# Four gated recurrences: the high products of n are split around the low products of r

**Trace summary.** How to read it: one execution, slowest core, us unless ns; L and a number is a source line. 1 busy time by engine, 2 the same in 40 slices (tenths; PEclk the granted TensorE clock), 3 DMA queues, 4 the chain that set the end, 5 groups by cost and what they waited for, 6 DMA issues and landing times.

```text
span 9005.2 us, 287443 instructions
## 1 busy us (share of the span) xinstructions
PE 7291.8 (81%) x110034; PEld 5949.2 (66%) x110034; DVE 5978.2 (66%) x21650; ACT 4065.4 (45%) x15092; POOL 2600.5 (29%) x2573
## 2 busy tenths in 40 slices
PE   8999999999999967777777777777777777777777
PEld 6777777777777755666565666656666666666666
DVE  5777767677777746666666666666666666666666
ACT  2333333333333325555555555555555555555554
POOL 5656666666656630000000000002221222222222
PEclk9999999999999975555555555555555555555555
DMA  0111111111111110000000000001111111111111
GB/s 17 17 17 17 22 27 17 17 17 17 17 17 17 21 22 17 16 16 17 16 16 16 17 16 16 16 22 46 48 48 47 48 48 48 48 48 48 46 47 49
DMA packets 481105, 246.65 MB, mean 27 GB/s; under 512 B 317407, under 2 KB 451423, under 8 KB 479169
## 3 DMA queue, kind: packets, MB, share of 16 engines
q1 hardware_dynamic: 480804, 242.66, 11.3%
HBM read 143.48 MB, written 99.09 MB: 27 GB/s over the span
## 4 chain that ended last, share of the span: by engine, by line
PE 27%; DVE 16%; ACT 15%; issue 4%; ACTq 0%; POOL 0%; DMA 0%; DVEq 0%; SPq 0%; POOLq 0%
PE ps_rz L1084 8%; DVE new L1022 7%; DVE h_hi L1024 6%; ACT cand L964 5%; PE ps_rz L1088 5%; PE ps_rz L1086 5%; ACT z L959 5%; PE ps_ns L1088 2%; ACT zc L961 2%; PE ps_ns L1086 2%; PE ps_ns L1084 2%; DVE state L1026 2%; PE ps_g L1111 1%; ACT zsig L975 1%; ACT hsig L971 1%
## 5 line engine op out<-in xcount | busy, mean ns | idle before, releaser
L1084 PE MATMUL ps_rz<-h_hi,wh_hi 97*128 97x16 f16 x18432 | 1586.3, 177 | 1386.7 <-DVE h_hi L1024 1362.7
L1084 PEld LDWEIGHTS ps_rz<-h_hi,wh_hi 97*128 97x128 f16 x18432 | 1215.8, 104 | 1984.5 <-DVE h_hi L1024 1984.5
L267 POOL TENSOR_TENSOR p_lo<-prob,p_hi 128x512 fp32r<-128x512 f32 (+1 forms) x1440 | 1747.2, 1215 | 1076.9 <-DVE p_hi L443 1062.1
L323 ACT ACTIVATE prob<-ps_st 128x512 f32<-128x512 f32 (+1 forms) x1440 | 798.0, 554 | 1670.0 <-PE ps_st L602 1551.3
L1086 PE MATMUL ps_rz<-h_hi,wh_lo 97*128 97x16 f16 x18432 | 1539.3, 174 | 0.0
L443 DVE CAST p_hi<-prob 128x512 fp32r<-128x512 f32 (+1 forms) x1440 | 909.5, 633 | 837.4 <-ACT prob L323 831.2
L946 ACT ACTIVATE hist<-state 96x64 f32<-96x64 f32 x2304 | 735.5, 319 | 1476.6 <-DVE state L1026 1476.6
L1011 DVE TENSOR_TENSOR t<-ps_ns,r 96x64 f32<-96x64 f32 x2304 | 507.3, 220 | 1332.5 <-ACT r L956 1332.5
L1086 PEld LDWEIGHTS ps_rz<-h_hi,wh_lo 97*128 97x128 f16 x18432 | 1242.6, 105 | 0.0
L1088 PE MATMUL ps_rz<-h_lo,wh_hi 96*128 96x16 f16 x18432 | 1173.2, 174 | 48.4 <-DVE h_lo L1028 48.4
L908 POOL TENSOR_TENSOR hsum<-h_fw,h_rv 96x256 f32<-96x256 f32 x288 | 201.6, 717 | 2730.0 <-DMA res<-x_scratch 2730.0
(11 more groups left out here) (159 smaller groups left out, 19245.9 us busy)
## 6 DMA issues: line engine op xcount, KB each, us to landing
state_scratch<-hist SPq DMA_DIRECT2D x288, 192.0 KB, 2.1
xw<-xhat_scratch SPq DMA_DIRECT2D x288, 96.0 KB, 1.9
h_fw<-state_scratch SPq DMA_DIRECT2D x144, 192.0 KB, 2.8
h_rv<-state_scratch SPq DMA_DIRECT2D x144, 192.0 KB, 2.7
xT_raw<-in_xT SPq DMA_DIRECT2D x16, 864.0 KB, 16.7
x_raw<-in_x SPq DMA_DIRECT2D x16, 864.0 KB, 8.8
x_scratch<-x SPq DMA_DIRECT2D x16, 864.0 KB, 5.6
xhat_scratch<-xhT SPq DMA_DIRECT2D x16, 864.0 KB, 16.4
```

Of the source, the lines that this page charges most:

```text
L267: pool.tensor_tensor(p_lo[:, q, 0:w], prob[:, q, 0:w], p_hi[:, q, 0:w].bitcast(F32), ALU.subtract).then_inc(sem("p_lo_done"), 1)
L323: act.activation(prob[:, g % PB, 0:w], ps_st[g % 2][:, 0:w], ACT.Exp).then_inc(sem("exp_done"), 1)
L1084: pe.matmul(out, wh_hi[:, w, :], h_hi[c][:, cols], start=(g == 2 and k == 0), stop=False, skip_group_check=True)
```

**Starting point.**

| | before |
|---|---|
| median of three executions | 9008.56 us (9008.41 to 9010.81) |
| the profiled execution, its own time | 9007.09 us |
| its span in the profile | 9005.2 us |
| recurrence, first and last product with h_lo | 3375.2 and 8974.0 us |
| busy over the span: PE, DVE, ACT | 81%, 66%, 45% |
| granted TensorE clock, 4500 to 8900 us | 0.50 of full speed |
| weight loads of L1088 that waited for h_lo, 3900 to 9005 us | 140 times, 61.2 us in all, 0.4 us the longest |
| VectorE waiting for r at L1011, same stretch | 1934 times, 1174.7 us in all |
| ScalarE waiting for L1014 at cand (L964), same stretch | 142 times, 75.4 us in all |
| first weight loads of two steps in a row | 6002.84 and 6005.14 us |
| ScalarE's zsig activations of the gate branch | 144 windows, two in a row, 0.81 us |

**Task.**

```python
gh = hprev @ whh.T + bhh
r = jax.nn.sigmoid(gxt[:, :h] + gh[:, :h])
z = jax.nn.sigmoid(gxt[:, h:2 * h] + gh[:, h:2 * h])
n = jnp.tanh(gxt[:, 2 * h:] + r * gh[:, 2 * h:])
hn = (1.0 - z) * n + z * hprev
```

**Change tried.** In each step TensorE issued all hi products of r (8 matmuls), all hi products of n (8), then the lo products of r (4) and of n (4). Now it issues n's hi products of slots 0 and 1 (4 matmuls) before the wait for `h_lo`, and those of slots 2 and 3 (4) behind r's lo products. The number of matmuls is the same.

```diff
+EARLY_SLOTS = 2
...
-            def product(c, f, j, g, part, stop=False):
-
-                for k in range(DK):
+            def product(c, f, j, g, part, slots=range(DK)):
+
+                for k in slots:
...
                 reached(pe, sem(f"h_hi_done{c}"), s)
                 product(c, f, j, 0, "hi")
-                product(c, f, j, 2, "hi")
+                product(c, f, j, 2, "hi", range(EARLY_SLOTS))
                 reached(pe, sem(f"h_lo_done{c}"), s)
                 product(c, f, j, 0, "lo").then_inc(sem(f"r_ready{c}"), 1)
+                product(c, f, j, 2, "hi", range(EARLY_SLOTS, DK))
                 product(c, f, j, 2, "lo").then_inc(sem(f"n_ready{c}"), 1)
                 product(c, f, j, 1, "hi")
                 product(c, f, j, 1, "lo").then_inc(sem(f"z_ready{c}"), 1)
```

**Predicted.** The recurrence's closed chain was taken to bound the kernel, with the completion of r's products deciding. About 2020 steps x 0.03 us = 61 us off 9008.6 us; predicted 8945 us, range 8910 to 8995 us.

**Effect.** About level: a run takes 0.13% more time than it did.

| | before | after |
|---|---|---|
| median of 22 executions | 9009.26 us (9006.18 to 9017.21) | 9021.3 us (9018.92 to 9028.56) |
| ratio after / before | | 1.0013, 95% interval 1.0007 to 1.0019 |
| span of the profiled execution | 9005.2 us | 9018.1 us |
| first h_hi of the recurrence | 3376.7 us | 3383.0 us |
| first to last h_hi | 5598.9 us | 5605.5 us |

The kernel became 12.0 us slower, where 64 us of gain had been forecast. The spans of the two traces differ by 12.9 us. In them the recurrence itself is 6.6 us longer; the other 6.3 us lie ahead of it, in the attention stage, whose code the change does not touch.

A forecast was written before the change was run, and what follows sets the result against it.

The forecast's parts named there:

- The step that failed: In the recurrence's steps: n's products end later, but r's activation takes its time in between; no size was given.
- nothing is gained there: In 140 recurrence steps where h_lo was already waited for, the change was to gain nothing.
- The steps in which ScalarE's gate activations hold up r: 144 steps of the recurrence, in which the change was to gain nothing.
- The count of steps: About 2020 recurrence steps, left after setting aside 140 and 144, each gaining 0.03 us: 61 us.
- The strongest way to a slower kernel: In the recurrence, tanh waits for zc's end, so z's 0.07 us delay sets cand: 9150 us at most; slower 0.10.

**Why the prediction was wrong.**

Forecast: 8945 us, 64 us faster, by r's products being complete 0.035 us earlier and 0.03 us gained in each of 2020 steps. Measured: 9021.3 us, 12.0 us slower.

**What set the outcome.** VectorE's t1, the product of r and n's state products, needs both r's activation and n's products; TensorE raises the semaphore n_ready with the last of these. The change made r 0.037 us earlier (1.015 to 0.978 us after h_hi, the state's high part) and n's last product 0.069 us later (0.866 to 0.935). t1 cannot start before 0.108 us after that product, 0.935 + 0.108 = 1.043 us, where it started at 1.048 before. So 0.005 of 0.037 us were left. The changed kernel with n_ready alone raised four matmuls earlier, r's and z's completion unmoved, took 8962.4 us; the kernel before with n alone made late took 9074.09 us, beside 9011.24 us as it was. Both show that n_ready sets t1.

**The step that failed** is the sentence that n's products end later, "but r's activation takes its time in between". It set n aside without a number. Before the change t1 started 0.182 us after n's last product, which looks like much room; but 0.108 of it is the way from that product to t1, so the room was 0.074 us. The change needed 0.069 + 0.037 = 0.106 us. The 0.108 us are long because the wait for n_ready is an instruction of its own on VectorE, with t1 about 0.066 us behind its start. With the two waits in the other order r paid that price instead, and the kernel took 9087.25 us. The Trainium skill, on the page "Perfetto Trace Analysis", section "Identifying Dependency Chains", says that an instruction that waits on several engines may have EventSemaphore instructions put ahead of it. The trace agrees: 2304 of them at this wait, one in each step.

**What turned almost no gain into a loss** was not in the forecast at all. In the second half the later z makes VectorE's z * state (`kept`) end 0.071 us later, beside the start of a GpSimd product of the output gate. That product takes 0.80 us for 0.72, and VectorE's next operation ends 0.08 us behind it: in 139 of 142 such steps some 0.072 us, in one 0.68 us, 10.8 us in all. With z's low products left out, so that z alone is early, the time was 9011.7 us beside 9011.24 of the kernel before, those GpSimd operations took 0.72 us again, and the plain step stayed at 2.287 us. Another 3.3 us are the second steps of each eight, where the wait for h_lo, the state's low part, was there all along: r gains nothing, n is 0.101 us later and uses up its 0.073 us of room. The forecast held that nothing is gained there; it is lost.

**What held.** r's products were complete 0.037 us earlier, for a forecast of 0.035, and z's start 0.069 us later, for 0.07. The steps in which ScalarE's gate activations hold up r gained 0.002 us or less.

**The count of steps was too high.** The forecast multiplied by 2020. With three slots of n ahead of the wait for h_lo, where r's gain does come through, it came in the first 1167 steps and in four of each eight after them, 1735 in all. The first, second, fourth and eighth of each eight gained 0.003 us or less, or lost: there GpSimd, the wait for h_lo, or ScalarE's gate activations set the pace. At 0.03 us a step the forecast's sum would have been 52 us and not 61.

**The strongest way to a slower kernel** that the prediction named, tanh (`cand`) waiting for the end of 1-z (`zc`) at 9150 us, did not happen: with n early, cand began 0.116 us behind zc's start and before its end. The kernel was slower by another way.

**Three slots instead of two** ahead of the wait, with all the work done, took 8953.89 us: r's low products begin as early, n's products end 0.052 us sooner, and the forecast gain appears (plain step 2.260 us).

**Left open:** the medians differ by 12.0 us and the spans of the two traces by 12.9, of which 6.6 lie in the recurrence. The attention stage, whose code is the same, was 6.3 us longer in the one profiled execution after. Other kernels with that same stage reached the first h_hi anywhere from 3377.7 to 3381.7 us (3376.7 before, 3383.0 after), the earliest of them with this change's order of products and the two waits swapped, so one trace each does not settle whether that part belongs to the change.

**What to carry to other kernels.**

When an order of work is changed to bring one input of an instruction earlier, write down for each of its other inputs when it arrives, how long its signal takes to that instruction, and what room is left; the room is the gap in the timeline less that way. Find the way in the trace at a step where that input is the last; where none is, the room is only known to be less than the gap. And look at what a delayed operation off the chain will run beside: an operation that nobody waits for can still hold up another engine.

**What the runs showed of the hardware.**

- On VectorE, of two waits in front of one instruction one was an instruction of its own, and the instruction started about 0.066 us behind it: 0.108 us from n's last product to t1, against 0.033 us from the end of r to t1 when r came last.
- The profile named r as the releaser of t1 in every kernel, also where n_ready held t1. With the waits in their first order the distance told them apart: 0.033 us when r was last, 0.065 when n was.
- At a granted clock of 0.50, TensorE's first four products after the wait for h_lo took 0.273 us to their end (0.449 to 0.722), against 0.254 us (0.505 to 0.759) without a stop in front. Of the 0.056 us by which they began earlier, 0.037 came through.
- A VectorE operation of 0.22 us on two SBUF tensors moved the end of a GpSimd operation that had started beside it by as much as its own end moved later: 0.022 us gave 0.025, 0.071 gave 0.074. The other way it gave little: 0.028 us earlier (with z alone early) moved it by 0.006.
